# Theta as one packet on ScalarE's queue, stage 0's row sum in two parts, the first block from PSUM, and new head steps of TensorE

### What does this kernel compute?

```python
N, F = 1354, 64                      # x [N, F], adj [N, N], theta [2], W [F, F], b [F]
def laplacian(A):
    d = A.sum(-1); r = 1 / sqrt(d)
    return A * r[:, None] * r[None, :]
def poly(A, theta):                  # I + t0*A + t1*A@A
    t = sigmoid(theta); P = seg = eye(N)
    for i in range(2):
        seg = seg @ A; P = P + seg * t[i]
    return P
h = maximum(layernorm(x), 0)
S = laplacian(poly(laplacian(adj), theta))
S = S * (rank of each element in its row, largest first, is below 4)
out = x + (S @ h) @ W.T + b
```

### What was edited?

Theta comes in as one packet on ScalarE's queue instead of 128 on SyncE's; ScalarE takes its exponential on one partition and a TensorE matmul with a row of ones spreads it. Block 0 of tile 0 comes in two transfers, of 806 and 548 columns. ScalarE sums the first part's rows, VectorE the second's. The scale s is now the reciprocal of a product, where it was a reciprocal times t. L_hi is written from the transposes in PSUM, by ScalarE, and for the diagonal blocks by VectorE. TensorE's passes in the head run for both tiles L_hi*A_hi first, then L_lo*A_hi, then L_hi*A_lo; the last two blocks run tile by tile. The transposes of the second and third batch stand after the second pass of blocks 2 and 6, where they stood after tile 0's part. The maximum with zero moves from GpSimd into ScalarE's copy of hT, and VectorE's first low_L2 goes ahead of its first matrix-vector product. The diff, cut to its core:

```diff
-        th = sb("th", [P, 2])
+        th, ones, th_one = V[0:1, P:P + 2], V[0:1, 0:P], V[0:1, P + 2:P + 4]
         t = sb("t", [P, 2])
+        t_inv = sb("t_inv", [P, 2])
+        deg_begun = sb("deg_begun", [P, 1])
         deg = sb("deg", [P, NB])
-        rdeg = sb("rdeg", [P, NB])
+        s_inv = sb("s_inv", [P, NB])
...
-            def load_head(m):
-
-                sp.dma_start(row_stage[:, m, 0:N], full_tiles(adj)[:, m, :]).then_inc(stage_in[m], 16)
+            def load_head(m, c0, c1, signal):
+
+                sp.dma_start(row_stage[:, m, c0:c1], full_tiles(adj)[:, m, c0:c1]).then_inc(signal, 16)
...
-            sp.dma_start(th[:, :], theta.partition_broadcast(P)).then_inc(theta_in, 16)
-            load_head(0)
-            load_head(1)
+            load_head(0, 0, SPLIT, first_cols_in)
+            load_head(0, SPLIT, N, stage_in[0])
+            load_head(1, 0, N, stage_in[1])
...
-            nc.gpsimd.tensor_scalar(xc, xc, 0.0, None, ALU.max).then_inc(ln_step, 1)
             pool.wait_ge(small_in, 48)
...
+            act.dma_start(th[0:1, :], theta.unsqueeze(0)).then_inc(theta_in, 16)
+            def first_row_sum():
+                act.wait_ge(first_cols_in, 16)
+                nc.scalar.activation(A_hi[:, 0, 0:SPLIT], row_stage[:, 0, 0:SPLIT], ACT.Copy,
+                                     accum_out=deg_begun[:, :]).then_inc(sum_begun, 1)
+                act.wait_ge(stage_in[0], stage_count(0))
+                nc.scalar.activation(A_hi[:, 0, SPLIT:N], row_stage[:, 0, SPLIT:N], ACT.Copy).then_inc(deg_ready, 1)
...
-            def head_scale(k, m0, m1):
+            def head_block(k, m0, high_to):
 
                 kr = lanes(k)
-                nc.scalar.activation(head_LT[0:kr, k % 4, m0:m1, :], T[0:kr, m0:m1, (k % 4) * P:(k % 4 + 1) * P],
+                turned = T[0:kr, :, (k % 4) * P:(k % 4 + 1) * P]
+                if k == 1:
+                    act.wait_ge(own_scaled, 1)
+                nc.scalar.activation(L_hi[0:kr, m0:high_to, k * P:(k + 1) * P], turned[:, m0:high_to, :],
+                                     ACT.Copy, scale=s[0:kr, k:k + 1]).then_inc(hd_Lhi, 1)
+                if k == 1:
+                    act.wait_ge(own_high, 2)
+                nc.scalar.activation(head_LT[0:kr, k % 4, m0:HEAD, :], turned[:, m0:HEAD, :],
                                      ACT.Copy, scale=s[0:kr, k:k + 1]).then_inc(hd_scaled, 1)
-
-            def head_high(k, m0, m1, count):
-                act.wait_ge(hd_scaled, count)
-                kr = lanes(k)
-                nc.scalar.activation(L_hi[0:kr, m0:m1, k * P:(k + 1) * P], head_LT[0:kr, k % 4, m0:m1, :],
-                                     ACT.Copy).then_inc(hd_Lhi, 1)
...
-            nc.scalar.activation(t[:, :], th[:, :], ACT.Exp, scale=-1.0).then_inc(th_exp, 1)
-            row_sum(0)
-            act.wait_ge(T_made, 1)
+            nc.scalar.activation(th_one, th[0:1, :], ACT.Exp, scale=-1.0).then_inc(th_exp, 1)
+            first_row_sum()
+            row_sum(1)
+            act.wait_ge(T_made, 2)
             act.wait_ge(s_ready, 1)
-            head_scale(0, 0, 1)
-            act.wait_ge(T_made, 2)
-            head_scale(0, 1, 2)
-            act.wait_ge(hd_diag, 1)
-            head_high(0, 0, 1, 1)
-            head_high(0, 1, 2, 2)
-            row_sum(1)
+            head_block(0, 1, 2)
             act.wait_ge(s_ready, 2)
-            head_scale(1, 0, 2)
-            act.wait_ge(hd_diag, 2)
-            head_high(1, 0, 2, 3)
+            head_block(1, 0, 1)
             row_sum(2)
...
-                head_scale(k, 0, 2)
-                head_high(k, 0, 2, k + 2)
-                if k % 4 == 3:
-
-                    act.sem_inc(T_used, 1)
+                head_block(k, 0, 2)
                 if k == 7:
                     act.wait_ge(sign_mended, 1)
+                    act.wait_ge(deg_whole, 1)
...
-            nc.scalar.activation(hT, hT_ps, ACT.Copy).then_inc(hT_copied, 1)
+            nc.scalar.activation(hT, hT_ps, ACT.Relu).then_inc(hT_copied, 1)
...
-            dve.wait_ge(th_exp, 1)
-            v.tensor_scalar_add(t[:, :], t[:, :], 1.0).then_inc(t_part, 1)
+            dve.wait_ge(th_spread, 1)
+            v.tensor_scalar_add(t_inv[:, :], T[:, 1, 0:2], 1.0).then_inc(t_part, 1)
             dve.wait_ge(t_part, 1)
-            v.reciprocal(t[:, :], t[:, :]).then_inc(t_ready, 1)
+            v.reciprocal(t[:, :], t_inv[:, :]).then_inc(t_ready, 1)
...
-                dve.wait_ge(deg_ready, k + 1)
+                if k:
+                    dve.wait_ge(deg_ready, k + 1)
+                else:
+                    dve.wait_ge(stage_in[0], stage_count(0))
+                    v.reduce_sum(deg[:, 0:1], row_stage[:, 0, SPLIT:N], AX.X).then_inc(deg_ended, 1)
+                    dve.wait_ge(deg_ended, 1)
                 if k == MIX:
                     v.tensor_scalar(deg[:, k:k + 1], deg[:, k:k + 1], sign_of_A[:, :], None,
                                     ALU.mult).then_inc(sign_mended, 1)
                     dve.wait_ge(sign_mended, 1)
-                v.reciprocal(rdeg[:, k:k + 1], deg[:, k:k + 1]).then_inc(rdeg_ready, 1)
-                dve.wait_ge(rdeg_ready, k + 1)
-                v.tensor_scalar(s[:, k:k + 1], rdeg[:, k:k + 1], t[:, 1:2], None, ALU.mult).then_inc(s_ready, 1)
-
-            def head_diagonal(k, count):
-                dve.wait_ge(hd_scaled, count)
+                if k == 0:
+                    dve.wait_ge(sum_begun, 1)
+                    v.tensor_scalar(s_inv[:, 0:1], deg[:, 0:1], deg_begun[:, :], t_inv[:, 1:2],
+                                    ALU.add, ALU.mult).then_inc(s_inv_ready, 1)
+                else:
+                    v.tensor_scalar(s_inv[:, k:k + 1], deg[:, k:k + 1], t_inv[:, 1:2], None,
+                                    ALU.mult).then_inc(s_inv_ready, 1)
+                dve.wait_ge(s_inv_ready, k + 1)
+                v.reciprocal(s[:, k:k + 1], s_inv[:, k:k + 1]).then_inc(s_ready, 1)
+
+            def own_block_high(k):
+
+                dve.wait_ge(T_made, k + 1)
+                dve.wait_ge(s_ready, k + 1)
+                if k == 1:
+                    dve.wait_ge(hd_scaled, 1)
+                v.scalar_tensor_tensor(L_hi[:, k, k * P:(k + 1) * P], T[:, k, k * P:(k + 1) * P], s[:, k:k + 1],
+                                       t0_ident[:, :], ALU.mult, ALU.add).then_inc(own_high, 1)
+
+            def first_block():
+
+                own_block_high(0)
+                v.scalar_tensor_tensor(head_LT[:, 0, 0, :], T[:, 0, 0:P], s[:, 0:1], t0_ident[:, :],
+                                       ALU.mult, ALU.add).then_inc(own_scaled, 1)
+                dve.wait_ge(own_high, 1)
+                dve.wait_ge(own_scaled, 1)
+                v.tensor_tensor(L_lo[:, 0, 0:P], head_LT[:, 0, 0, :], L_hi[:, 0, 0:P].bitcast(f32),
+                                ALU.subtract).then_inc(hd_Llo, 1)
+
+            def head_diagonal(k):
+                dve.wait_ge(hd_scaled, k + 1)
                 v.tensor_tensor(head_LT[:, k, k, :], head_LT[:, k, k, :], t0_ident[:, :], ALU.add).then_inc(hd_diag, 1)
 
-            def head_low(k, m0, m1, count):
-                dve.wait_ge(hd_Lhi, count)
+            def head_low(k, m0, m1):
+                dve.wait_ge(hd_Lhi, k + 1)
+                dve.wait_ge(hd_scaled, k + 1)
+                if k == 1:
+                    dve.wait_ge(own_high, 2)
+                    dve.wait_ge(hd_diag, 1)
...
-            head_diagonal(0, 1)
+            first_block()
+            v.tensor_scalar(deg[:, 0:1], deg[:, 0:1], deg_begun[:, :], None, ALU.add).then_inc(deg_whole, 1)
             low(0)
-            head_low(0, 0, 1, 1)
-            head_low(0, 1, 2, 2)
+            head_low(0, 1, 2)
             scale_of(1)
-            head_diagonal(1, 3)
-            head_low(1, 0, 2, 3)
+            own_block_high(1)
+            head_diagonal(1)
+            head_low(1, 0, 2)
...
             v.tensor_tensor(LT2[:, 2 * P:3 * P], LT2[:, 2 * P:3 * P], t0_ident[:, :], ALU.add).then_inc(LT_ready, 1)
+            low_L2(0)
             times_vector(0, yv, 0, 1)
-            low_L2(0)
             times_vector(0, yv, 1, 2)
             low_L2(1)
...
 
                 for m in range(HEAD):
-                    hi, lo = L_hi[:, m, P:2 * P], L_lo[:, m, P:2 * P]
                     for c0, c1 in CH:
-                        mm.matmul(U[m][:, c0:c1], lo, A_hi[:, 1, c0:c1], start=False, stop=False)
-                        mm.matmul(U[m][:, c0:c1], hi, A_hi[:, 1, c0:c1], start=False, stop=False)
+                        mm.matmul(U[m][:, c0:c1], L_hi[:, m, P:2 * P], A_hi[:, 1, c0:c1], start=False, stop=False)
+                pe.wait_ge(hd_Llo, 3)
+                for m in range(HEAD):
+                    for c0, c1 in CH:
+                        mm.matmul(U[m][:, c0:c1], L_lo[:, m, P:2 * P], A_hi[:, 1, c0:c1], start=False, stop=False)
                 pe.wait_ge(lo_ready, lo_count(1))
                 for m in range(HEAD):
```

(118 more changed lines are left out.)

### Where does the old version spend its time?

The page is one execution under the profiler, slowest core; times in us unless marked ns, Lnnn a source line. Parts: engine busy times, 40 slices in busy tenths (PEclk is TensorE's granted clock), DMA queues, the critical chain, the costliest instruction groups (busy, mean ns, idle before and its releaser), DMA issues.

```text
span 238.4 us, 3414 instructions
## 1 busy us (share of the span) xinstructions
PE 233.1 (98%) x1194; PEld 198.0 (83%) x1194; DVE 190.2 (80%) x319; ACT 90.7 (38%) x192; POOL 68.0 (29%) x75
## 2 busy tenths in 40 slices
PE   6999999999999999999999999999999999999995
PEld 6888888878898889889889888988988988886794
DVE  1597979999925979978879979969987997939585
ACT  3796795395518026043426226224222622020000
POOL 3000005610023700000000681465167055452642
PEclk9999999999999999999999999999999999999999
DMA  5988804653992833999547302101000000000010
GB/s 186 423 323 302 185 22 131 163 100 110 344 340 79 240 123 95 298 259 270 108 138 190 59 22 78 15 22 33 0 22 16 7 10 19 14 11 11 21 66 20
DMA packets 23703, 29.06 MB, mean 122 GB/s; under 512 B 14635, under 2 KB 19042, under 8 KB 23690
## 3 DMA queue, kind: packets, MB, share of 16 engines
q1 hardware_dynamic: 22170, 27.11, 38.7%
q0 software_dynamic: 1520, 1.79, 3.0%
HBM read 28.18 MB, written 0.71 MB: 121 GB/s over the span
## 4 chain that ended last, share of the span: by engine, by line
PE 93%; DVE 2%; DMA 2%; ACT 1%; issue 1%; SPq 0%; DVEq 0%; ACTq 0%
PE U L1031 28%; PE U L1032 28%; PE U L1033 28%; PE U L1027 3%; PE U L1026 3%; DMA row_stage<-in_adj_dram 2%; PE T L1005 1%; DVE A_lo L674 1%; PE U L1105 1%; ACT A_hi L488 1%; ACT prod L568 1%; PE U L1013 1%; PE U L1018 1%; PE U L1014 1%; DVE y_out L885 0%
## 5 line engine op out<-in xcount | busy, mean ns | idle before, releaser
L1031 PE MATMUL U<-A_hi,L_lo 128*128 128x512 f32 (+5 forms) x331 | 119.9, 363 | 0.2 <-ACT prod L568 0.2
L1032 PE MATMUL U<-A_lo,L_hi 128*128 128x512 f32 (+5 forms) x331 | 119.6, 362 | 0.0
L1033 PE MATMUL U<-A_hi,L_hi 128*128 128x512 f32 (+5 forms) x331 | 119.6, 362 | 0.0
L1031 PEld LDWEIGHTS U<-A_hi,L_lo 128*128 128x128 f32 (+1 forms) x331 | 60.7, 183 | 10.7 <-ACT prod L568 0.4
L1032 PEld LDWEIGHTS U<-A_lo,L_hi 128*128 128x128 f32 (+1 forms) x331 | 60.6, 183 | 10.1
L1033 PEld LDWEIGHTS U<-A_hi,L_hi 128*128 128x128 f32 (+1 forms) x331 | 60.5, 183 | 10.2
L461 POOL DMA_INDIRECT scrap<-g_scratch,scrap x24 | 26.4, 1102 | 87.5 <-DVE scrap L906 78.6
L506 ACT ACTIVATE LT<-LT,s 128x128 f32<-128x128 f32 x80 | 24.3, 389 | 35.8 <-DVE LT L723 35.8
L461 POOL DMA_INDIRECT h<-g_scratch,scrap x20 | 23.5, 1175 | 14.5 <-DVE scrap L906 9.6
L568 ACT ACTIVATE prod<-U 128x1354 f32<-128x1354 f32 (+1 forms) x10 | 13.0, 1298 | 36.2 <-PE U L1027 29.0
L827 DVE CUSTOM_DVE_ANT_0 prod<-prod,vec_bc 128x1354 f32<-128x1354 f32 (+1 forms) x15 | 23.3, 1554 | 2.2 <-DMA prod<-in_adj_dram 1.6
(11 more groups left out here) (153 smaller groups left out, 186.8 us busy)
## 6 DMA issues: line engine op xcount, KB each, us to landing
prod<-in_adj_dram SPq DMA_DIRECT2D x19, 677.0 KB, 5.5
row_stage<-in_adj_dram SPq DMA_DIRECT2D x32, 160.0 KB, 4.7
vec_bc<-vec_scratch SPq DMA_DIRECT2D x3, 677.0 KB, 3.9
row_stage<-in_adj_dram SPq DMA_DIRECT2D x2, 677.0 KB, 5.1
V<-in_adj_dram SPq DMA_DIRECT2D x2, 677.0 KB
prod<-in_adj_dram SPq DMA_DIRECT2D x2, 338.5 KB
row_stage<-in_adj_dram SPq DMA_DIRECT2D x32, 16.0 KB
scrap<-g_scratch,scrap POOLq DMA_INDIRECT x24, 2.4
```

The costliest lines, as they stand in the source:

```text
L1031: mm.matmul(o, lo, A_hi[:, k, c0:c1], start=(k == 0), stop=False)
L1032: mm.matmul(o, hi, A_lo[:, k, c0:c1], start=False, stop=False)
L1033: return mm.matmul(o, hi, A_hi[:, k, c0:c1], start=False, stop=False)
```

### What were the times without the change?

| | |
|---|---|
| median of 3 runs | 240.23 us (240.03 to 240.35) |
| profiled execution, its own time | 240.17 us |
| its span in the profile | 238.4 us |
| mean granted TensorE clock | 1.0 of full speed |
| TensorE matmul busy | 233.1 us (98%) |
| VectorE busy | 190.2 us (80%) |
| ScalarE busy | 90.7 us (38%) |
| GpSimd busy | 68.0 us (29%) |

### What happened to the run time?

The edit hardly moved the run time (+0.33%).

The changed kernel takes 240.95 us (median of 7 runs, 240.82 to 241.17). The kernel before takes 240.09 us in the same comparison. The ratio is 1.0033, with a 95% interval of 1.0024 to 1.0042, so the change makes the kernel slower by about a third of a per cent. The profiled execution took 241.17 us, with a span of 239.4 us, at a granted clock of 1.0.

The account below looks back on a forecast made before the run. TensorE was taken to bound the kernel, its end moved by its start and the handover to tile 2. Handover 1.05 plus VectorE's shorter wait 0.3 gave 1.35 us off, about 238.9 us, range 238.0 to 240.0.

Parts of the forecast that it names:

- one GpSimd operation less: Late in the head: a shorter wait of VectorE, with one GpSimd operation gone, may add 0.3 us of gain.
- The start: Head of tile 0: first real matmul at 6.95 us instead of 8.97, block 1 near 11.55 instead of 13.21, 1.66 earlier.
- The handover: TensorE's restart with tile 2, after ScalarE's copy of tile 0: chain moves 1.66 - 0.62 = about 1.05 us earlier.
- TensorE early and then waiting: End of the head: TensorE may finish earlier and then wait about 0.6 us for ScalarE's copy of tile 0.
- The strongest way to a slower kernel: Late smaller transfers eat the start's gain, later transposes push the handover back: about 240.9 us; slower by over 0.2%: 0.06.

### Why was the prediction wrong?

The kernel was forecast to go from 240.2 to 238.9 us, and went from 240.09 to 240.95.

**The main cause.** The changed kernel is slower because a VectorE step on the chain to TensorE's restart now waits for a GpSimd addition. The change moves the maximum with zero from GpSimd into a copy of ScalarE. The prediction put this down as one GpSimd operation less, which may save VectorE 0.3 us. It cost VectorE 0.95. Late in the head VectorE runs two mixing steps (scalar_tensor_tensor, the last two blocks of L_hi). GpSimd's next operation, the addition of b, has two inputs and moved up into the maximum's place, beside the second of these steps, which went from 985 to 1922 ns. That step stands on the chain through VectorE's turning to ScalarE's copy of tile 0, for which TensorE waits before it restarts with tile 2, and the restart went from 51.32 to 51.82 us (the mixing steps began 0.17 sooner, and 0.28 came back behind them). Three runs show the cause. With the maximum put back on GpSimd the changed kernel took 239.67 us, beside 240.18 of before (ratio 0.9992, 0.9971 to 1.0013). With the maximum alone taken from the kernel before, that took 241.35 us (1.0036, 1.0017 to 1.0055), as large a slowdown as the whole change's (1.0033). With the addition made to wait for VectorE, the step took 470 ns and the changed kernel 240.06 us (0.9994, 0.9983 to 1.0004). The profiles agree on the size: from the start of the mixing steps to the restart they show 11.94 to 11.97 us in the five kernels with the addition beside the second step, and 11.27 and 11.11 in the two with the maximum there.

The timeline of before had what was needed. The maximum stood right behind another GpSimd operation, with VectorE's two mixing steps beside both, at 1578 and 985 ns. I never asked which GpSimd operation would come next when one went, nor what VectorE would run beside it.

The Trainium skill (SBUF — State Buffer, section "SBUF: two separate sides") says that VectorE and GpSimd share a pair of SBUF ports as an exclusive lock, held for the whole instruction, and that a VectorE instruction with two SBUF inputs takes part in it against a GpSimd instruction that reads SBUF. The trace agrees for GpSimd's two-input operations: VectorE's step ends when GpSimd's has ended. In the changed kernel the first mixing step (39.88, 1582 ns) ended 0.28 us after GpSimd's multiplication (41.18), the second 0.29 after the addition (43.02). That is less than the 470 ns that the second takes alone, so the records show the wait but not to the tenth when it began or ended. For the one-input maximum it is not settled who waited: in the kernel before, the second mixing step ended near 42.5 us and the maximum at 43.47, and no run shows the maximum alone. GpSimd can be the one that waits: its one-input copy of 148 columns took 1.74 us in the changed kernel (at 8.42), beside VectorE's two-input A_lo until 9.99, and 0.31 in the kernel before.

**A second collision on the same chain, overlooked.** Behind its second turning VectorE adds the diagonal to V (128x128, two inputs), beside GpSimd's multiplication for h. In all eight profiles this step ended 0.14 to 0.15 us after that multiplication. It took 1.20 us in the kernel before and 1.13 in the changed one, and 0.31 with the maximum back, where VectorE came to it late. So about 0.8 us of the chain is a wait for GpSimd here too, in the kernel before as well; no run removed it by an edit of its own.

**The start, 1.66 us earlier at block 1: too large.** It came 0.52 earlier in the changed kernel's profile, and 0.77 (12.44) with the maximum back. Block 0 landed near 5.0 us, 0.4 earlier than forecast (5.73 less 0.35), and the scaling from PSUM worked, but the first matmul came at 7.88 and not at 6.95. The term that was missing is TensorE's fillers, matmuls that only keep it busy: theta, ready at 2.97, was spread only at 4.91, so VectorE began its sum at 6.04, 1.0 us after the data. Spreading theta sooner moved that sum to 4.94 but left the first matmul at 7.88, since the same fillers then stood ahead of the transposes and of the matmul. So the fillers and theta's steps hold the start together, and no run has freed it of both. Then TensorE gave back 0.57 of its 1.09 us until block 1, where 0.35 was forecast: tile 1's transfer let ScalarE go on only at 8.39. With the maximum back it did so at 6.60, and block 1 came 0.25 sooner.

**The handover, pulled 1.05 us earlier by the start (1.66) less the later transposes (0.62): wrong.** The arithmetic of the first link held: 0.52 of the start less 0.62 for the transposes is -0.10, and ScalarE's row sum came at 20.02 where it came at 19.94. But the chain does not pass such a gain on. With the transposes one pass earlier the row sum came at 18.73, and block 10 still let ScalarE go on only at 30.25 (29.76 in the changed kernel), where it goes on when that block's data has landed; the kernel took 240.94 us, as without it. In all six kernels that hold the rest of the change, the mixing steps start 10.12 to 10.13 us after block 10 lets ScalarE go on. The prediction had taken block 10's transfer for a link that moves with the ones ahead of it; what bounds it is not shown. A second transfer stands behind it. With the maximum back, VectorE waited for the data of its second turning until 47.52 (47.12 in the kernel before), and that kernel's chain of waits leads from this transfer back through SyncE's issues to the end of the third batch of transposes. Those issues begin at 35.45 there and at 35.73 in the kernel before, so this way had 0.28 us to give and not 1.05.

**TensorE early and then waiting (0.6 us forecast): right in kind.** It ended its head at 50.47 where it ended at 51.16, and waited 1.35 us. The 0.69 us by which it was earlier were lost in that wait.

**The strongest way to a slower kernel** that the prediction named (the two smaller transfers of block 0 land late and eat the start's gain, and the later transposes push the handover back) had the right time, 240.9 us, by luck: block 0's transfers were not late, and the row sum behind the transposes moved by only 0.08 us.

**What stays open.** The profiled execution of the changed kernel took 1.00 us longer, while the restart and the last store came 0.50 and 0.51 later. The other 0.5 lies behind the issue of the last store. There the profiles show 2.0 to 2.2 us in the kernel before, with the maximum back and with the addition held back, and 2.4 to 2.5 in the other five, the ones with the addition beside the second mixing step. Theta's second queue is not the cause: moving its packet to the other queue did not take the 0.5 away (241.18 us), and the kernel before with only the maximum gone, which has no second queue for theta, shows 2.4 too. Why these five differ there is not shown. With the maximum back, whether the rest of the change gains anything is not settled either: the ratio's interval, 0.9971 to 1.0013, has no change in it.

### What carries over to other kernels?

Taking an operation off GpSimd isn't free of cost for VectorE: everything behind it on GpSimd moves up, so look in the timeline at what will then run beside VectorE's two-input steps on the chain to the end. When a start is made earlier, follow the gain link by link to the next transfer, and ask whether it is bound by its issue or by the DMA engines. Filler matmuls stand in order like any other work: a small matmul that others wait for has to go ahead of them, and they must not be put in front of the next one instead.

### What did the runs show of the hardware?

One VectorE step (scalar_tensor_tensor, 94x256 float32, both inputs in SBUF) took 470 ns alone, 983 to 985 ns beside GpSimd's one-input maximum, and 1920 to 1923 ns beside GpSimd's two-input addition of 704 elements per partition, alike in five kernels. Beside GpSimd's two-input operations VectorE's two-input steps ended 0.14 to 0.15 us (128x128) or 0.28 to 0.29 us (the mixing steps) after GpSimd's. In reach of the same addition a VectorE tensor_scalar of 11 elements took 1.05 us where it took 0.18, and ended at 43.84 us, the addition at 43.81. GpSimd's addition took 1.88 us in this collision and 1.71 beside VectorE's turning; no run has it alone. Its one-input copy of 148 columns took 1.74 us beside a two-input VectorE step and 0.31 without.
